# Second attention of a two-layer kernel: heads in four padded 32-row groups, loaded by two transfers

## The chip, the cores and the metric

The kernel runs on one core of a Trainium2 chip. The metric is the time of one execution on the device, in microseconds (us); the time before is 1831.64 us, the median of three runs (1829.79 to 1834.75).

The engines by the names that profile and code use: PE is TensorE's matmul, PEld its weight load, DVE is VectorE, ACT ScalarE, POOL GpSimd, SP the sync engine, on whose queue most DMAs are issued.

## The reference

Two layers, each an attention-like stage and a mixture of experts, on x of shape (4, 1024, 128). The stage that is changed is the attention of the second layer. Per batch of 1024 rows it has 16 heads of 8 values; queries, keys and values are the same projection p:

```
p = einsum('bsd,ed->bse', x, Wv) + bv            # (4, 1024, 128)
p = p.reshape(b, s, 16, 8).transpose(0, 2, 1, 3)
q = k = v = p
scores = einsum('bhqd,bhkd->bhqk', q, k) / sqrt(8)
attn = softmax(scores, axis=-1)
out = einsum('bhqk,bhkd->bhqd', attn, v)         # then @ Wo + bo
```

In the kernel's input the batch is viewed so that a sequence is 1024 long (B = 4, N = 1024). The first layer (linear and grouped attention, then 64 experts of which 8 count per row) and the second layer's experts (8, of which 2 count) come before and after it and are computed as before.

## The kernel before

The program runs its stages one after the other: first attention (to about 222 us), first experts (to 645), a preparation of the second attention (to 722), the second attention (to 1532), second experts.

**Precision.** The scores are products of p with itself in split form: p = PH + PL, where PH is p rounded to fp32r and PL the rest, and p·p is taken as PH·PH + PH·PL + PL·PH. So a head of 8 values needs 24 contraction rows. `TB` = 512 is the width of a matmul, `HG` = 4 heads are a group of heads, `NG` = 16 groups in all, `DK` = 8.

**Preparation.** A loop over the four batches normalises x, projects it, and makes PF (L841), PH (L1031, ScalarE) and PL (L844). `store_halves(b)` (L404) writes PH and PL of a batch to the DRAM tensors `phd` and `pld`. PF of a batch waits until the stores of the batches before it have landed (L840, semaphore `ph_w`). After the first batch SP loads group 0 by `load_lr(0, 0)`.

**L and R.** For each of two parities there is L (128 partitions, four slices of N columns, one per head) and R (128 partitions, N columns). R holds all four heads' 96 rows, three blocks of 32. L's slice j holds head j's rows and zeros elsewhere, so that a contraction over 96 rows gives the head's scores alone. GpSimd zeroes L once (L511), and SP copies ones into two rows per slice (L394); those rows meet two rows of R with the negated row maxima, high and low part, so the contraction of the scores has 104 rows. `load_lr` (L396) issues 3 transfers into R and 12 into L per group.

**The loop of the second attention.** TensorE's program is `group` (L1331): per group of heads 16 chunks k, each 128 keys against 512 queries for four heads. A chunk has:
- four `scores` matmuls (L1298), two into PA and two into PB;
- four or five slots (`pslot`, L1315): 66 per group, of which 64 are maxima (L1325) for what comes later, and two are transposes of the collected maxima (L1329). They rotate over three PSUM banks (`slot_bank`), and a slot waits for VectorE's reduction of the slot three before it (L1320);
- `products` (L1302): four products of the exponentials with VA, each fp32 and so two matmul instructions in the trace, into four groups of 32 output partitions of one bank.

The order is fixed by `cuts`: one slot, scores of the first pair, one slot, scores of the second pair, one or two slots, the products, one slot. VectorE reduces every maximum (L861), and from 32 of them makes the negated maximum (L864), whose transpose it splits (L869, L871). SP then stores both halves and loads them into R (`maxima`, L418 to L426). ScalarE takes the exponentials (L1047), 1024 columns at a time, and copies the sums out (L1052), which `store_out` (L428) stores. Before the loop come 49 slots by themselves (`PRO`).

SP's queue in the loop, per group: wait for the previous group's products, `load_lr` for the next group, `maxima` of half 1, `store_out` of half 0, `maxima` of half 0 of the next group, `store_out` of half 1. At the kernel's start the queue holds x, the constants, the weights of the first experts (L348 to L350), and then, in the loop over batches, the copy QQ<-QA (L354), which L1171 of the first attention needs.

Of the kernel before, what the change touches and what calls it, by code (L numbers as in the profile page):

```python
# [10 lines left out]
F32 = mybir.dt.float32  # L11
R32 = mybir.dt.float32r

P = 128
# [5 lines left out]
def shape_constants(N, QK):  # L20

    half = QK // 2
    pos = np.arange(N, dtype=np.float32)
    inv = (np.float32(10000.0) ** (-np.arange(half, dtype=np.float32) / np.float32(half))).astype(np.float32)
    ang = (pos[:, None] * inv[None, :]).astype(np.float32)
    sin, cos = np.sin(ang).astype(np.float32), np.cos(ang).astype(np.float32)
    heads = P // QK
    cos_t = np.tile(np.concatenate([cos, cos], 1).T, (heads, 1))
    sin_t = np.tile(np.concatenate([-sin, sin], 1).T, (heads, 1))
    return {  # L30
        "c_cos": cos_t.astype(np.float32),
        "c_sin": sin_t.astype(np.float32),
        "c_ident": np.eye(P, dtype=np.float32),

    }


def build_program(nc, a, out):
# [33 lines left out]
    MR = 3 * HG * DK  # L72
# [6 lines left out]
    with ctx:  # L79
# [5 lines left out]
        v2 g0p g1p g0 g1 lkt lk kvp kv st tb att ot0 ot1 og0 og1 yp y y_var y_std yn yw yb xr wu_h  # L85
# [139 lines left out]
        L = [sb("attn1b", f"L{i}", [P, HG, N], R32) for i in range(2)]  # L225
# [9 lines left out]
        ONE = nc.alloc_sbuf_tensor_at("ONE", [P, N], R32, offset=base + 54 * KB + 32 * KB)  # L235
# [29 lines left out]
        pld = nc.dram_tensor("pld", [NG * 32, N], F32)  # L265
        od = nc.dram_tensor("od", [NG * HG, 32, N], F32)
# [42 lines left out]
        def nth(n=0, c=0):  # L309

            return n + (c + 1)
# [22 lines left out]
        def _(sp):  # L334
# [16 lines left out]

            with sp.Fori(0, B) as b:
                sp.wait_ge(sem["qr"], nth(b))
                sp.dma_start(QQ[64:96, :], QA[0:32, :]).then_inc(sem["qqd"], 16)  # L354
                sp.wait_ge(sem["cwt"], nth(b))
                sp.dma_start(gd[:, bass.ds(b * N, N)], CWT[:, bass.ds(b * N, N)]).then_inc(sem["gd_w"], 16)
# [32 lines left out]
            sp.wait_ge(sem["l_zero"], nth(0, 2))  # L389


            for par in range(2):
                for j in range(HG):
                    sp.dma_start(L[par][MR + j:MR + 2 * HG:HG, j, :].bitcast(F32), ONE[0:2, :].bitcast(F32)).then_inc(sem["lr"], 16)  # L394

            def load_lr(g, par):  # L396
                for r, (l, q) in enumerate(((phd, phd), (phd, pld), (pld, phd))):
                    sp.dma_start(R[par][HG * DK * r:HG * DK * (r + 1), :].bitcast(F32),
                                 q[bass.ds(g * 32, 32), :]).then_inc(sem["lr"], 16)
                    for j in range(HG):  # L400
# [14 lines left out]
            sp.wait_ge(sem["ph_w"], 32 * B + 16)  # L415
            sp.wait_ge(sem["gs"], nth(0, B - 1))

            def maxima(g, half, par, slot):  # L418
# [6 lines left out]
                sp.dma_start(R[par][MR:MR + 2 * HG, TB * half:TB * half + TB].bitcast(F32),  # L425
                             md[half][par].rearrange("x j q -> (x j) q")).then_inc(sem["m_r"], 16)  # L426
# [68 lines left out]
        def _(pool):  # L495
# [15 lines left out]
            for t, v in ((L[0], 0.0), (L[1], 0.0), (ONE, 1.0)):  # L511
                pool.memset(t[:].bitcast(F32), v).then_inc(sem["l_zero"], 1)
# [11 lines left out]
            pool.wait_ge(sem["l_zero"], nth(0, 4))  # L524
# [65 lines left out]
        def _(dve):  # L590
# [262 lines left out]
            def slot(x, idx, g, par):  # L853
# [5 lines left out]
                if kind == "max":  # L859
                    half, c4, j, h = u // 32, (u % 32) // 8, (u % 8) // 2, u % 2  # L860
# [63 lines left out]
        def _(act):  # L924
# [129 lines left out]
            act.wait_ge(sem["lr"], 16 * (2 * HG + 15))  # L1054
# [56 lines left out]
        def _(pe):  # L1111
# [179 lines left out]
            def scores(g, k, par, pair):  # L1291

                half, kc = k // 8, k % 8
                if kc == 0 and pair == 0:
                    pe.wait_ge(sem["m_r"], g * 32 + 16 * (half + 1))
# [19 lines left out]
            def pslot(x, idx, g, par):  # L1315
# [5 lines left out]
                if kind == "max":  # L1321
                    if u == 0:
                        pe.wait_ge(sem["lr"], (g + ahead) * (15 * 16) + 16 * (2 * HG + 15))
                    c, j, h = u // 8, (u % 8) // 2, u % 2
                    mm(mb, L[gp][0:MR, j, P * c:P * c + P], R[gp][0:MR, TB * h:TB * h + TB],  # L1325
# [137 lines left out]
```

## Time and profile before

| what | before |
|---|---|
| three runs, median (lowest to highest) | 1831.64 us (1829.79 to 1834.75) |
| the profiled execution, its own time | 1828.42 us |
| span in that profile | 1826.6 us |
| PE busy | 1686.6 us, 92% |
| PEld busy | 1085.5 us, 59% |
| DVE busy | 1425.6 us, 78% |
| ACT busy | 1092.3 us, 60% |
| POOL busy | 309.7 us, 17% |
| mean granted clock of TensorE | 0.949 |

How to read it: the shares of busy time are means over stages with different limits, so each stage is read by itself. The granted clock is given as a share of 2.4 GHz: 1.00 is 2.4 GHz, 0.50 is 1.2 GHz. A row of the timeline has the start in us, the time in us, engine, line, operation, what is written and read, the shape (for a matmul contraction rows * output partitions, then the streamed operand), and xN if N neighbours are merged; in brackets the engine's idle time before it and what ended it. A row of the windows has the stretch, its length, busy time of PE, PEld, DVE, ACT and POOL with the number of instructions, then the granted clock, the DMA share and GB/s. A row of DMA issues has count, size and the median time to landing.

### The profile page before, as it was taken

What the parts mean: (1) busy time and instruction counts of PE and PEld (TensorE: products, weight loads), DVE (VectorE), ACT (ScalarE), POOL (GpSimd) and SP (SyncE); (2) the same over time, 40 slices, a digit from 0 to 9 for tenths busy, and PEclk for the clock granted to TensorE, in tenths of its full rate; (3) what the DMA queues carried; (4) which work ended last, traced back from release to release, by engine and by line L of the source; (5) the groups of instructions that cost most, each with busy time, mean ns of one, the idle gap of its engine ahead of it and who ended that gap; (6) DMA issues with size and microseconds to landing.
All of it is one profiled execution on the core that took longest, in us unless ns stands there. A gap on an engine that the chain in (4) does not pass through costs nothing.

```text
span 1826.6 us, 30717 instructions
## 1 busy us (share of the span) xinstructions
PE 1686.6 (92%) x7976; PEld 1085.5 (59%) x7976; DVE 1425.6 (78%) x2708; ACT 1092.3 (60%) x1458; POOL 309.7 (17%) x190
## 2 busy tenths in 40 slices
PE   4686779999999956999999999999999999999998
PEld 4564558767767645555555555555555554777776
DVE  5878689888888877888888888888888881666666
ACT  2222358777777733366666666666666667555555
POOL 0221200000000033200000000000000002777786
PEclk8878879999999967699999999999999999999999
DMA  6000168888899831010100001001101102233321
GB/s 188 9 6 9 26 146 161 170 163 165 164 168 164 157 113 72 19 31 31 30 24 21 22 30 30 30 30 30 30 24 30 30 13 63 82 82 86 84 82 53
DMA packets 98491, 131.05 MB, mean 72 GB/s; under 512 B 35760, under 2 KB 46328, under 8 KB 98056
## 3 DMA queue, kind: packets, MB, share of 16 engines
q1 hardware_dynamic: 89232, 113.77, 28.1%
q10 hardware_dynamic: 9216, 16.78, 3.1%
q8 instruction: 18, 0.29, 0.1%
q14 instruction: 25, 0.20, 0.0%
HBM read 113.25 MB, written 16.65 MB: 71 GB/s over the span
## 4 chain that ended last, share of the span: by engine, by line
PE 57%; DVE 1%; issue 1%; DMA 0%; POOL 0%; ACT 0%; POOLq 0%; DVEq 0%; SPq 0%; ACTq 0%
PE PD L1311 14%; PE PC L1325 11%; PE PA L1298 7%; PE PB L1298 7%; PE PD L1325 4%; PE PC L319 2%; PE PC L321 1%; PE PB L319 1%; PE PC L320 1%; PE PB L321 1%; PE PB L320 1%; PE PA L321 1%; PE PA L319 1%; PE PA L320 1%; DVE MX L861 1%
## 5 line engine op out<-in xcount | busy, mean ns | idle before, releaser
L861 DVE TENSOR_REDUCE MX<-PC 128x1 f32<-128x512 f32 x704 | 459.5, 683 | 102.6 <-PE PC L1325 102.6
L1047 ACT ACTIVATE EX<-PA 128x1024 f32<-128x1024 f32 x256 | 262.0, 1023 | 285.2 <-PE PA L1298 256.6
L1325 PE MATMUL PC<-R,L 96*128 96x512 f32 x704 | 297.0, 447 | 2.2 <-ACT GTT L1039 2.0
L1311 PE MATMUL PD<-EX,VA 128*32 128x512 f32 x2048 | 273.6, 606 | 0.6 <-ACT EX L1047 0.6
L1047 ACT ACTIVATE EX<-PB 128x1024 f32<-128x1024 f32 x256 | 260.5, 1018 | 0.2 <-PE PB L1298 0.2
L1325 PEld LDWEIGHTS PC<-R,L 96*128 96x128 f32 x704 | 128.6, 193 | 181.4 <-DVE MX L861 162.8
L559 POOL TENSOR_TENSOR HF<-AH,GB 128x512 f32<-128x512 f32 x128 | 209.5, 1640 | 156.5 <-DVE AH L904 156.2
L861 DVE TENSOR_REDUCE MX<-PD 128x1 f32<-128x512 f32 x320 | 218.0, 681 | 19.0 <-PE PD L1325 19.0
L767 DVE TENSOR_TENSOR HF<-SU,GB 128x512 f32<-128x512 f32 x256 | 176.9, 691 | 59.2 <-DMA GB<-gd 38.4
L997 ACT ACTIVATE HH<-HF 128x512 fp32r<-128x512 f32 (+1 forms) x264 | 165.4, 627 | 44.1 <-DVE HF L767 41.1
L904 DVE SCALAR_TENSOR_TENSOR AH<-PB,COL,S 128x512 f32<-128x512 f32 x128 | 95.9, 750 | 117.9 <-ACT S L1092 111.5
L747 DVE TENSOR_TENSOR HL<-HF,HH 128x512 fp32r<-128x512 f32 (+1 forms) x264 | 180.6, 684 | 1.0 <-ACT HH L997 0.2
L1298 PE MATMUL PA<-R,L 104*128 104x512 f32 x512 | 163.6, 400 | 0.0
L1298 PE MATMUL PB<-R,L 104*128 104x512 f32 x512 | 162.2, 398 | 0.0
L1325 PE MATMUL PD<-R,L 96*128 96x512 f32 x320 | 136.7, 427 | 0.0
L319 PE MATMUL PC<-HH,WDH 128*128 128x512 f32 (+1 forms) x264 | 115.4, 437 | 20.2 <-DVE HL L747 12.1
L1010 ACT ACTIVATE SU<-PA 128x512 f32<-128x512 f32 x176 | 105.0, 597 | 42.4 <-PE PA L321 40.4
L1074 ACT ACTIVATE HH<-HF 128x512 fp32r<-128x512 f32 x128 | 80.9, 632 | 75.3 <-POOL HF L559 74.3
L529 POOL COPY VA<-V 128x256 f32 (+1 forms) x16 | 6.4, 400 | 693.8 <-PE PD L1311 693.8
L1298 PEld LDWEIGHTS PA<-R,L 104*128 104x128 f32 x512 | 96.7, 191 | 29.9 <-ACT EX L1047 8.2
L1092 ACT ACTIVATE S<-PA,COL 128x512 f32<-128x512 f32 x128 | 87.5, 684 | 41.9 <-PE PA L321 37.9
L1298 PEld LDWEIGHTS PB<-R,L 104*128 104x128 f32 x512 | 97.3, 191 | 24.8 <-ACT EX L1047 2.4
(238 smaller groups left out, 2726.2 us busy)
## 6 DMA issues: line engine op xcount, KB each, us to landing
GB<-gd SPq DMA_DIRECT2D x512, 128.0 KB, 6.4
GB<-gd ACTq DMA_DIRECT2D x64, 256.0 KB, 3.3
od<-OSB SPq DMA_DIRECT2D x32, 256.0 KB, 2.1
R<-phd SPq DMA_DIRECT2D x32, 128.0 KB
L<-phd SPq DMA_DIRECT2D x128, 32.0 KB
WUL_RAW<-in_w_up SPq DMA_DIRECT2D x1, 2080.0 KB, 10.0
X<-in_x SPq DMA_DIRECT2D x4, 512.0 KB, 7.7
W1R<-in_w SPq DMA_DIRECT2D x2, 1024.0 KB
```

What stands on the lines that cost most here:

```text
L319: nc.tensor.matmul(out, w[0], x[0], start=start, stop=False)
L559: pool.tensor_tensor(HF1[p % 4][:], AH[p % 2][:], GB1[e % GBS1][:], ALU.mult).then_inc(sem["hf1"], 1)
L747: tt(HL[u % 3][0:M, :], HF[u % 3][0:M, :], HH[u % 3][0:M, :], ALU.subtract).then_inc(sem["lo"], 1)
L767: tt(HF[p % 3][:], SU[p % 2][:], GB[p % GBS][:], ALU.mult).then_inc(sem["hf"], 1)
L861: nc.vector.tensor_reduce(MX[gp][:, half, j, c4, h:h + 1], mb, AX.X, ALU.max).then_inc(sem["red"], 1)
L904: nc.vector.scalar_tensor_tensor(out=AH[p % 2][:], in0=bank(2 + p % 2), scalar=COL1[:, 2 + p:3 + p], in1=S1[p % 2][:], op0=ALU.add, op1=AL ...
L997: fn(HH[u % 3][0:M, :], HF[u % 3][0:M, :], copy).then_inc(sem["hi"], 1)
L1010: fn(SU[p % 2][0:M, :], bank(p % 3)[0:M, :], ACT.Silu).then_inc(sem["silu"], 1)
L1047: fn(EX1[(2 * k + pair) % 4][:], (PA, PB)[pair][:], ACT.Exp, scale=SCALE).then_inc(sem["exq"], 1)
L1298: last = mm((PA, PB)[pair][:, TB * jj:TB * jj + TB], L[par][0:MR + 2 * HG, 2 * pair + jj, P * kc:P * kc + P], R[par][0:MR + 2 * HG, TB * h ...
L1311: last = mm(bank(7)[32 * j:32 * j + 32, :], VA[par][:, kc, j, :], EX1[(2 * k + j // 2) % 4][:, TB * (j % 2):TB * (j % 2) + TB], start=(kc ...
L1325: mm(mb, L[gp][0:MR, j, P * c:P * c + P], R[gp][0:MR, TB * h:TB * h + TB], start=True, stop=True).then_inc(sem["mx"], 1)
```

## The change

L becomes a tensor of 128 partitions and N columns, like R. Both have four groups of 32 partitions, one per head: rows 0 to 23 the three thirds of 8 rows, rows 24 to 29 zero in L and R, rows 30 and 31 ones in L and the two parts of the negated maximum in R. Scores contract the head's 32 rows, maxima the first 30.

Both are put together in DRAM. New tensors `lsc` and `rsc` hold 32 rows for each of the 64 heads. Their last 8 rows are filled once, at the start of the program, from a constant, by two transfers on SP's queue behind the weights. In `store_halves`, after the store of a batch's halves has landed, six DRAM to DRAM transfers per batch place the thirds. `load_lr` is then one transfer into L and one into R. The ones and GpSimd's zeroing of L are left out, as is ScalarE's wait for the first load; the maxima go back into R by two transfers with a step of 32 partitions instead of one. The order of the maxima inside eight is changed: the head is now the fastest index, not the half.

```diff
-    MR = 3 * HG * DK
+    MR = 30
+    HR = 32
...
-        L = [sb("attn1b", f"L{i}", [P, HG, N], R32) for i in range(2)]
+        L = [sb("attn1b", f"L{i}", [P, N], R32) for i in range(2)]
...
+            for i, scratch in enumerate((lsc, rsc)):
+                sp.dma_start(scratch[:, 3 * DK:32, :], a["c_pad"][8 * i:8 * i + 8, :].unsqueeze(0).to_broadcast([NG * HG, 8, N])
+                             ).then_inc(sem["pad"], 16)
...
-            sp.wait_ge(sem["l_zero"], nth(0, 2))
-            for par in range(2):
-                for j in range(HG):
-                    sp.dma_start(L[par][MR + j:MR + 2 * HG:HG, j, :].bitcast(F32), ONE[0:2, :].bitcast(F32)).then_inc(sem["lr"], 16)
             def load_lr(g, par):
-                for r, (l, q) in enumerate(((phd, phd), (phd, pld), (pld, phd))):
-                    sp.dma_start(R[par][HG * DK * r:HG * DK * (r + 1), :].bitcast(F32),
-                                 q[bass.ds(g * 32, 32), :]).then_inc(sem["lr"], 16)
-                    for j in range(HG):
-                        rows = slice(HG * DK * r + DK * j, HG * DK * r + DK * j + DK)
-                        sp.dma_start(L[par][rows, j, :].bitcast(F32), l[bass.ds(g * 32 + j * DK, DK), :]).then_inc(sem["lr"], 16)
+                for dst, scratch in ((L, lsc), (R, rsc)):
+                    sp.dma_start(dst[par][:].bitcast(F32), scratch[bass.ds(g * HG, HG), :, :].rearrange("h r n -> (h r) n")
+                                 ).then_inc(sem["lr"], 16)
...
+                sp.wait_ge(sem["ph_w"], b * 32 + 48)
+                for scratch, thirds in ((lsc, (phd, phd, pld)), (rsc, (phd, pld, phd))):
+                    for r, third in enumerate(thirds):
+                        sp.dma_start(scratch[bass.ds(b * (P // DK), P // DK), DK * r:DK * r + DK, :],
+                                     third[bass.ds(b * P, P), :].rearrange("(h d) n -> h d n", d=DK)).then_inc(sem["lr_w"], 16)
             store_halves(0)
-            sp.wait_ge(sem["ph_w"], 32 + 16)
+            sp.wait_ge(sem["pad"], 32)
+            sp.wait_ge(sem["lr_w"], 96)
             load_lr(0, 0)
             with sp.Fori(0, B - 1) as i:
                 store_halves(i + 1)
-            sp.wait_ge(sem["ph_w"], 32 * B + 16)
+            sp.wait_ge(sem["lr_w"], 96 * B)
...
-                sp.dma_start(R[par][MR:MR + 2 * HG, TB * half:TB * half + TB].bitcast(F32),
-                             md[half][par].rearrange("x j q -> (x j) q")).then_inc(sem["m_r"], 16)
+                for x in range(2):
+                    sp.dma_start(R[par][MR + x:P:32, TB * half:TB * half + TB].bitcast(F32),
+                                 md[half][par, x]).then_inc(sem["m_r"], 16)
...
-            for t, v in ((L[0], 0.0), (L[1], 0.0), (ONE, 1.0)):
-                pool.memset(t[:].bitcast(F32), v).then_inc(sem["l_zero"], 1)
...
-                    half, c4, j, h = u // 32, (u % 32) // 8, (u % 8) // 2, u % 2
+                    half, c4, h, j = u // 32, (u % 32) // 8, (u % 8) // 4, u % 4
...
-                    last = mm((PA, PB)[pair][:, TB * jj:TB * jj + TB], L[par][0:MR + 2 * HG, 2 * pair + jj, P * kc:P * kc + P],
-                              R[par][0:MR + 2 * HG, TB * half:TB * half + TB], start=True, stop=True)
+                    rows = slice(32 * (2 * pair + jj), 32 * (2 * pair + jj) + HR)
+                    last = mm((PA, PB)[pair][:, TB * jj:TB * jj + TB], L[par][rows, P * kc:P * kc + P],
+                              R[par][rows, TB * half:TB * half + TB], start=True, stop=True)
...
-                    c, j, h = u // 8, (u % 8) // 2, u % 2
-                    mm(mb, L[gp][0:MR, j, P * c:P * c + P], R[gp][0:MR, TB * h:TB * h + TB],
+                    c, h, j = u // 8, (u % 8) // 4, u % 4
+                    mm(mb, L[gp][32 * j:32 * j + MR, P * c:P * c + P], R[gp][32 * j:32 * j + MR, TB * h:TB * h + TB],
```

## Rows read from the trace of the kernel before

**Rows 1.** The page's chain that ended last, by line.

```profile
PE PD L1311 14%; PE PC L1325 11%; PE PA L1298 7%; PE PB L1298 7%; PE PD L1325 4%; PE PC L319 2%; PE PC L321 1%; PE PB L319 1%; PE PC L320 1%; PE PB L321 1%; PE PB L320 1%; PE PA L321 1%; PE PA L319 1%; PE PA L320 1%; DVE MX L861 1%
```

**Rows 2.** Windows: a steady stretch of the second attention.

```profile
1150.00:1300.00 150.00, 150.00 (x790) 77.61 (x790) 125.35 (x214) 98.45 (x104) 1.20 (x3) 1.00 0.10 31
```

**Rows 3.** Timeline of one steady chunk.

```profile
1105.61 0.19 PEld L1325 LDWEIGHTS PD<-R,L 96*128 96x128 f32 x1 [0.84 <-DVE MX L861]
...
1106.15 0.69 DVE L861 TENSOR_REDUCE MX<-PD 128x1 f32<-128x512 f32 x1 [0.58 <-PE PD L1325]
1106.18 0.63 PE L1298 MATMUL PA<-R,L 104*128 104x512 f32 x2
...
1107.35 0.40 PE L1325 MATMUL PD<-R,L 96*128 96x512 f32 x1
...
1107.68 1.06 PE L1311 MATMUL PD<-EX,VA 128*32 128x512 f32 x8
...
1108.68 0.30 PEld L1325 LDWEIGHTS PC<-R,L 96*128 96x128 f32 x2 [0.84 <-DVE MX L861]
```

**Rows 4.** Timeline of SP: stores of sums one group of heads apart.

```profile
1100.38 0.36 SPq L431 DMA_DIRECT2D od<-OSB  x1
...
1149.45 0.36 SPq L431 DMA_DIRECT2D od<-OSB  x1
```

**Rows 5.** Timeline of PE in the first attention: 32-row transposes and products.

```profile
39.99 0.46 PE L1165 MATMUL PA<-IDN,QA 32*128 32x32 f32 x5 [2.02 <-DVE V L650]
40.24 0.37 PE L1171 MATMUL PD<-QQ,QA 32*128 32x128 f32 x1
```

**Rows 6.** Timeline ahead of the attention's loop: a reduce and the weight load it releases.

```profile
727.71 0.68 DVE L861 TENSOR_REDUCE MX<-PD 128x1 f32<-128x512 f32 x1
...
728.45 0.29 PEld L1325 LDWEIGHTS PD<-R,L 96*128 96x128 f32 x1 [0.31 <-DVE MX L861]
```

**Rows 7.** Timeline of the first chunk, at a granted clock of 0.50.

```profile
755.80 0.63 PE L1325 MATMUL PC<-R,L 96*128 96x512 f32 x1
...
756.36 1.94 PE L1311 MATMUL PD<-EX,VA 128*32 128x512 f32 x8
...
758.23 0.29 PEld L1325 LDWEIGHTS PC<-R,L 96*128 96x128 f32 x1 [1.66 <-issue]
...
758.39 0.34 PEld L1325 LDWEIGHTS PD<-R,L 96*128 96x128 f32 x1
...
759.06 0.69 DVE L861 TENSOR_REDUCE MX<-PC 128x1 f32<-128x512 f32 x1 [1.90 <-PE PC L1325]
```

**Rows 8.** Windows: the slots ahead of the loop, its first scores, its first steady chunks.

```profile
722.20:751.20 29.00, 28.79 (x49) 13.96 (x50) 28.21 (x50) 1.65 (x2) 21.29 (x8) 0.50 0.07 13
751.20:756.30 5.10, 5.10 (x12) 3.15 (x10) 2.61 (x5) 3.22 (x4) 0.00 (x0) 0.50 0.41 119
...
759.70:770.00 10.30, 10.30 (x54) 5.51 (x52) 8.36 (x15) 6.43 (x7) 0.00 (x0) 1.00 0.00 0
```

**Rows 9.** Third batch: window of L1171 alone, timeline of L1177, window of all behind.

```profile
145.65:149.05 3.40, 3.40 (x16) 3.40 (x16) 0.50 0.00 0
...
149.36 3.90 PE L1177 MATMUL PA<-V,LK 128*32 128x256 f32 x11
...
152.10:156.00 3.90, 3.44 (x14) 1.32 (x12) 3.66 (x27) 1.60 (x2) 0.00 (x0) 1.00 0.00 0
```

**Rows 10.** Preparation: DMA issues of the halves' stores; timeline of SP and DVE.

```profile
phd<-PH SPq DMA_DIRECT2D x4, 512.0 KB, 2.7
...
689.87 0.39 SPq L407 DMA_DIRECT2D phd<-PH  x1
...
701.59 1.92 DVE L841 TENSOR_SCALAR PF<-PB,COL 128x1024 f32<-128x1024 f32 x1
```

**Rows 11.** Start of the kernel: a window, and timeline of SP.

```profile
20.00:24.00 4.00, 4.00 (x27) 3.92 (x25) 1.34 (x1) 1.39 (x2) 2.02 (x2) 1.00 0.95 405
...
37.61 0.60 SPq L354 DMA_DIRECT2D QQ<-QA  x1
```

More of the change, by code:

```diff
@@ L33, in shape_constants @@
         "c_ident": np.eye(P, dtype=np.float32),
+        "c_pad": np.repeat(np.float32([0.0, 1.0, 0.0]), [6, 2, 8])[:, None] * np.ones((1, N), np.float32),
     }
@@ L84, in build_program @@
         z_std z xt xf xth xtl zt zf zth ztl aff sig bi cs cst cwt qp qs qa qb qr v1p v2p vb1 vb2 v1
-        v2 g0p g1p g0 g1 lkt lk kvp kv st tb att ot0 ot1 og0 og1 yp y y_var y_std yn yw yb xr wu_h
+        v2 g0p g1p g0 g1 lkt lk kvp kv st tb att ot0 ot1 og0 og1 yp y y_var y_std yn yw yb xr lr_w pad wu_h
         wu_l wd_h wd_l up silu hf hi lo gd_w down yt ytp d_x e_var e_std exn ext exf exth extl lg
@@ L233, in build_program @@
         ML = [sb("attn1", f"ML{i}", [HG * 4, P], R32) for i in range(2)]
-        ONE = nc.alloc_sbuf_tensor_at("ONE", [P, N], R32, offset=base + 54 * KB + 32 * KB)
         F1 = E1 * 2 * P
@@ L265, in build_program @@
         pld = nc.dram_tensor("pld", [NG * 32, N], F32)
+        lsc = nc.dram_tensor("lsc", [NG * HG, 32, N], F32)
+        rsc = nc.dram_tensor("rsc", [NG * HG, 32, N], F32)
         od = nc.dram_tensor("od", [NG * HG, 32, N], F32)
@@ L523, in _ @@
                 pool.memset(t[:], 1.0).then_inc(sem["l_zero"], 1)
-            pool.wait_ge(sem["l_zero"], nth(0, 4))
+            pool.wait_ge(sem["l_zero"], nth(0, 1))
             def value_columns(g, par):
@@ L1052, in out_half @@
                 fn(OSB[k // 8][:], bank(7), copy).then_inc(sem["osb"], 1)
-            act.wait_ge(sem["lr"], 16 * (2 * HG + 15))
             exps(0, 0)
@@ L1294, in scores @@
                 if kc == 0 and pair == 0:
-                    pe.wait_ge(sem["m_r"], g * 32 + 16 * (half + 1))
+                    pe.wait_ge(sem["m_r"], g * 64 + 32 * (half + 1))
                 pe.wait_ge(sem["exq"], nth_free(g * 32, 2 * (k - 1) + pair))
                 for jj in range(2):
-                    last = mm((PA, PB)[pair][:, TB * jj:TB * jj + TB], L[par][0:MR + 2 * HG, 2 * pair + jj, P * kc:P * kc + P],
-                              R[par][0:MR + 2 * HG, TB * half:TB * half + TB], start=True, stop=True)
+                    rows = slice(32 * (2 * pair + jj), 32 * (2 * pair + jj) + HR)
+                    last = mm((PA, PB)[pair][:, TB * jj:TB * jj + TB], L[par][rows, P * kc:P * kc + P],
+                              R[par][rows, TB * half:TB * half + TB], start=True, stop=True)
                 last.then_inc(sem["sc"], 1)
@@ L1322, in pslot @@
                     if u == 0:
-                        pe.wait_ge(sem["lr"], (g + ahead) * (15 * 16) + 16 * (2 * HG + 15))
-                    c, j, h = u // 8, (u % 8) // 2, u % 2
-                    mm(mb, L[gp][0:MR, j, P * c:P * c + P], R[gp][0:MR, TB * h:TB * h + TB],
+                        pe.wait_ge(sem["lr"], (g + ahead) * 32 + 32)
+                    c, h, j = u // 8, (u % 8) // 4, u % 4
+                    mm(mb, L[gp][32 * j:32 * j + MR, P * c:P * c + P], R[gp][32 * j:32 * j + MR, TB * h:TB * h + TB],
                        start=True, stop=True).then_inc(sem["mx"], 1)
```

## Prediction

> **What bounds the kernel now.** I read the page first, then the windows with the granted clock, the timeline of one steady chunk of the second attention, and last the places where 32-row operands already run. The page's chain of waits ends mostly on TensorE's products (L1311), maxima (L1325) and scores (L1298) [rows 1]. In the steady attention TensorE is busy for all of 150 us, VectorE for 125 and ScalarE for 98, at a granted clock of 1.00 [rows 2]. The reader is to see the repeating chunk: two scores take 0.63 us and one matmul of that size 0.40, so neighbours start 0.23 us apart, one behind the other; then eight products start within 1.00 us (1107.68 to 1108.68) [rows 3]. A group of heads, 16 chunks, takes 49.07 us from one store of its sums to the next [rows 4]: 3.067 us a chunk. TensorE's throughput sets it.
>
> **The tile edit.** Maxima go from 96 to 30 contraction rows and scores from 104 to 32, with 512 columns as before. Neighbours sit in different 32-row groups of the array. Fewer rows alone shorten nothing, as the columns stay; a gain must come from overlap. One place shows it: 32-row transposes on partitions 96 to 127 (L1165) are still running when products on partitions 64 to 95 (L1171) start at 40.24 us, and five of the transposes are through within 0.46 us, 0.09 each [rows 5]. No row has 512-column ones overlapping, so I bound a chunk's 8.125 tiles (four scores, 66 slots in 16 chunks) from both sides: 0.09 us each, 0.7 us, and 0.23 each, 1.9 us as now. I take overlap across groups, as the only row on it shows. Here the Trainium skill ("TensorE: Matmul & The Clock Gate", Part 3, on packing small matmuls) gives a speed-up of 3.07 for four row tiles of 512 columns; by it, as an estimate, the 1.9 us would be 0.6. The sum doesn't use it.
>
> With overlap another chain comes last. The maxima rotate over three PSUM banks and a chunk has four of them, so the one ahead of the products needs the bank of the one right behind the previous products. At a clock of 1.00: from that first one's weight load to its reduce 0.54 us (1105.61 to 1106.15); the reduce 0.69; its release 0.06 (727.71 + 0.68 to 728.45) [rows 6]; the last one's weights 0.11 (two loads take 0.30, one 0.19) and from its start to the products 0.33 (1107.35 to 1107.68); products 1.00 [rows 3]. Sum 2.73 us instead of 3.067.
>
> At a clock of 0.50 the same terms are 0.83 (758.23 to 759.06), 0.69, 0.06, 0.16 (758.23 to 758.39), 0.56 (755.80 to 756.36) and 1.87 (756.36 to 758.23) [rows 7]. Sum 4.17 us.
>
> **Which clock.** This decides the sign. The stage is entered at 1.2 GHz: the first 49 slots, where TensorE waits for VectorE, stand at 0.50. So does 751.20 to 756.30, where TensorE has hardly a gap but runs only maxima of 96 and scores of 104 rows. Only behind the first products, with their 128 rows (they start at 756.36), do rows show 1.00, which is 2.4 GHz [rows 7, 8]. More telling is 145.65 to 149.05: all 3.40 us are filled by L1171's 32-row matmuls, at 0.50. Then L1177 follows, with 128 rows and only 32 output columns, and from 152.10 the clock is 1.00 [rows 9]. So back-to-back 32-row work did not bring the clock up where 128-row work then did. In the new chunk everything but 1.87 us of products is such work, and thinner, as it waits for the bank chain. I take it that the stage stays at 1.2 GHz.
>
> Counts: 15 groups of 16 chunks and the first four of the last have maxima, 244 chunks. (4.17 - 3.067) x 244 = +269 us. The last 12 have only scores and products; there the products' 1.87 - 1.00 counts: +10 us.
>
> **The loads.** Per group of heads, 15 transfers of 768 KB in all become two of 512 KB each. Neither is waited for in the steady stage. A 512 KB store of halves lands in 2.7 us [rows 10], so two of that size should be in by some 6 us, ahead of slot 16, 3.9 chunks on (10.6 us at the shortest chunk). Zero; if late, group by group. The maxima return by two strided transfers instead of one: one more issue on SP, 0.36 us by the store's row [rows 4], twice a group. Scores need them 2.4 chunks behind the slot, 6.5 us at the shortest, against four short steps on VectorE, SP and the queue. Hidden; without that cover 0.36 x 32 = 12 us. Leaving out POOL's zeroing and the L<-ONE loads brings nothing: what follows waits for the normalised input.
>
> **Set-up.** Two padding transfers of 2.1 MB each queue on SP behind the weights and ahead of QQ<-QA, issued at 37.61 us and needed by L1171 at 40.24 [rows 5, 11]. At the 405 GB/s of 20 to 24 us [rows 11], 4.2 MB take 10 us, at half that 21, and I let them start at 31: QQ lands between 41 and 54. L1171, and VectorE behind it, wait 0 to 14 us; I take 6, nearer the low end, since both sides of these transfers are long rows. In the preparation, six DRAM to DRAM transfers (3.1 MB) per batch enter SP's queue between the stores of one batch and the next, 8 to 15 us at the same rates; VectorE's PF (L841) waits for the previous batch's store, issued at 689.87 against PF at 701.59 [rows 10], so a store behind these transfers may come late. SP also holds the first load of L and R, the later stores and the first maxima behind its wait. 0 to 15 us; I take 4, as a slack of some 9 us (701.59 less 689.87 and 2.7) covers most.
>
> **Sum.** 1828.4 (the profiled execution) + 269 + 10 + 6 + 4 = 2117.4 us. The median of the three runs lies 3.2 us above that execution, so the forecast is 2121.
>
> **Rivals.** (1) The clock rises behind the first products, as now, and holds: TensorE still runs 1.0 us of full-height products in every 2.73, and overlapping row groups may count together. For it: [rows 8]. Against: [rows 9]. (2.73 - 3.067) x 244 = -82, set-up +10: 1756, median 1760. It is also where the skill's speed-up, named above, would lead if the clock stayed as it is.
>
> (2) The clock goes up and down within the stage, as the forecast's reason and rival (1)'s are close: between the two times, 1800 to 2080, middle 1940.
>
> (3) Tiles don't overlap and the clock is low. One tile is then 0.46 us (0.56 less the 0.10 by which 0.33 exceeds 0.23): 8.125 x 0.46 + 0.16 + 0.10 + 1.87 = 5.87 us a chunk, +684: about 2530. It decides once neighbours in different groups start a full matmul apart. For it: no row of 512-column overlap; against: [rows 5].
>
> (4) Nothing of it acts: no overlap, high clock, 3.067 us a chunk, set-up +10: 1842.
>
> **Numbers.** Forecast 0.54, (1) 0.25, (2) 0.13, (3) 0.04, (4) 0.04. The forecast's own range, with set-up from 0 to 29 and 0.1 us a chunk either way, is 2085 to 2165. Without (1) it would hold only about 0.65, so the range reaches to it: 1745 to 2160. About 0.3% is what a measurement of this kernel can tell from no change. Faster: (1) and a sliver of (2), 0.27; within 0.3%: 0.02; slower: the rest, 0.71.
>
> **What would show it.** A granted clock near 0.5 to the end of the attention; eight products in 1.87 us; chunks of 4.2 us; neighbours in different row groups less than 0.2 us apart; longer idle time of VectorE ahead of L861; QQ<-QA landing later; PF of later batches later. With the clock at 1.00 the forecast is wrong in that step, and the chunk should be 2.7 us. If neighbours stay 0.23 or 0.46 us apart, it is wrong in the step on overlap. If the clock is low but the chunk is not near 4.2, the bank chain was not what came last.

## The result and the profile after

| | kernel before | changed kernel |
|---|---|---|
| executions | 4 | 4 |
| median | 1831.37 us | 1791.9 us |
| lowest and highest | 1829.79, 1834.75 us | 1788.36, 1857.66 us |
| profiled execution, its span | 1828.4, 1826.6 us | 1791.51, 1789.7 us |
| mean granted clock of TensorE in it | 0.949 | 0.921 |

The ratio is 0.9776, with a 95% interval of 0.9753 to 0.9798: faster by 2.2%, where the forecast said slower. The interval rests on three of the four executions; the fourth, 1857.66 us, has a mean granted clock of 0.871 where the others have 0.920 to 0.923. The experiments show that this spread belongs to the changed kernel.

The steady stretch of the second attention, by windows with busy time of PE, PEld, DVE, ACT and POOL, then granted clock, DMA share and GB/s. It answers to [rows 2]:

```profile
1150.00:1300.00 150.00, 134.26 (x886) 50.04 (x885) 139.15 (x240) 109.44 (x116) 1.20 (x3) 1.00 0.12 42
```

TensorE is no longer full (134 of 150 us, before 150) and VectorE is fuller (139, before 125). The timeline of one steady chunk answers to [rows 3]:

```profile
1105.77 0.18 PEld L1327 LDWEIGHTS PC<-R,L 30*128 30x128 f32 x1 [0.64 <-DVE MX L863]
...
1106.20 1.06 PE L1313 MATMUL PD<-EX,VA 128*32 128x512 f32 x8
...
1107.20 0.49 PE L1327 MATMUL PC<-R,L 30*128 30x512 f32 x1
...
1107.20 0.50 PE L1327 MATMUL PD<-R,L 30*128 30x512 f32 x1
...
1107.21 0.73 PE L1300 MATMUL PA<-R,L 32*128 32x512 f32 x2
1107.57 0.18 PEld L1327 LDWEIGHTS PC<-R,L 30*128 30x128 f32 x1
...
1107.66 0.49 PE L1300 MATMUL PB<-R,L 32*128 32x512 f32 x2
1107.73 0.69 DVE L863 TENSOR_REDUCE MX<-PC 128x1 f32<-128x512 f32 x1 [0.21 <-PE PD L1327]
...
1108.90 1.06 PE L1313 MATMUL PD<-EX,VA 128*32 128x512 f32 x8
```

Two maxima and a score, in three row groups, start within 0.01 us. Seven tiles of 512 columns start between 1107.20 and 1107.66, where seven of them took 7 x 0.23 = 1.6 us in a row before. Then TensorE waits: the fourth maximum (1105.77) has stood 0.64 us for the reduce that empties its bank, and the products start 0.43 us behind it. The stores of the sums give a whole group of heads; they answer to [rows 4] (timeline of SP):

```profile
1105.42 0.37 SPq L435 DMA_DIRECT2D od<-OSB  x1
...
1149.40 0.37 SPq L435 DMA_DIRECT2D od<-OSB  x1
```

43.98 us in place of 49.07. But that is not so from the start. Windows of the slots, of the loop's first stretch and of the rest; they answer to [rows 8]:

```profile
735.40:764.20 28.80, 27.88 (x52) 13.04 (x53) 28.11 (x49) 1.76 (x2) 21.21 (x8) 0.51 0.49 164
764.20:855.20 91.00, 83.97 (x350) 23.04 (x349) 55.66 (x96) 44.14 (x47) 0.40 (x1) 0.50 0.09 30
855.20:1469.60 614.40, 546.93 (x3595) 201.89 (x3594) 569.73 (x976) 448.25 (x474) 5.21 (x13) 1.00 0.11 36
```

For 91 us the loop runs at 0.50, then at 1.00 to its last dozen chunks, which begin with another 3.4 us at 0.50. The timeline from the last chunks at 0.50 to the first at 1.00:

```profile
845.31 0.79 PE L1327 MATMUL PC<-R,L 30*128 30x512 f32 x2
...
846.88 0.79 PE L1327 MATMUL PC<-R,L 30*128 30x512 f32 x1 [0.35 <-DVE MX L863]
...
849.47 0.79 PE L1327 MATMUL PC<-R,L 30*128 30x512 f32 x1
...
851.76 1.94 PE L1313 MATMUL PD<-EX,VA 128*32 128x512 f32 x8
853.63 0.38 PE L1331 MATMUL PD<-IDN,MN 128*16 128x128 f32 x1
853.94 0.79 PE L1327 MATMUL PC<-R,L 30*128 30x512 f32 x1
...
854.80 0.64 PE L1327 MATMUL PD<-R,L 30*128 30x512 f32 x1
855.38 1.06 PE L1313 MATMUL PD<-EX,VA 128*32 128x512 f32 x8
```

A chunk at 0.50 takes 849.47 - 845.31 = 4.16 us and holds a wait of 0.35 us for the reduce. The rise comes 1.6 us behind a slot that turns maxima (L1331), where this wait is missing: the last maximum ahead of the products (854.80) starts without a wait.

The 2.70 us that are named below as the chunk are the ordinary one (products at 1106.20 and 1108.90). The mean over a group of heads, with its two turns, is 43.98 / 16 = 2.75.

**Where the time went.** The loop goes from 780.7 us (751.3 to 1532.0) to 729.6 (764.2 to 1493.8): -51.1. In it 15.25 groups gain 5.09 each, 78 us, and the stretch at 0.50 gives back 91.0 x (1 - 2.70/4.16) = 32 us. Of the other 5 us about half is the kernel before's own low stretch behind its first products (to 759.7), the rest lies ahead of the first products and in the last twelve chunks. Ahead of the loop 12.9 us are lost, behind it 1.3. Together -36.9, the difference of the spans.

### The profile page after: what moved, and what is told of

It reads as the page before. It is cut to its first block, busy times and chain, and to the rows that moved or that the text cites. A ratio compares the mean times of both kernels' runs of the same rounds, so it can differ in the third digit from the quotient of the medians.

```text
span 1789.7 us, 30388 instructions
## 1 busy us (share of the span) xinstructions
PE 1568.3 (88%) x7976; PEld 920.7 (51%) x7976; DVE 1419.0 (79%) x2708; ACT 1090.7 (61%) x1458; POOL 301.7 (17%) x187
## 4 chain that ended last, share of the span: by engine, by line
PE 51%; DVE 12%; SPq 12%; issue 5%; DMA 2%; ACT 2%; POOL 0%; DVEq 0%; ACTq 0%; POOLq 0%
PE PD L1313 15%; SPq L375 12%; PE PC L1327 11%; DVE MX L863 10%; PE PD L1327 4%; PE PC L321 3%; PE PC L323 2%; PE PC L322 2%; PE PA L321 2%; PE PA L323 2%; PE PA L322 2%; PE PB L321 2%; PE PB L323 2%; PE PB L322 2%; DMA GB<-gd 1%
## 5 line engine op out<-in xcount | busy, mean ns | idle before, releaser
L1327 PE MATMUL PC<-R,L 30*128 30x512 f32 x704 | 303.4, 525 | 62.2 <-DVE MX L863 60.1
L1313 PE MATMUL PD<-EX,VA 128*32 128x512 f32 x2048 | 292.0, 644 | 0.7 <-ACT EX L1049 0.6
L1327 PEld LDWEIGHTS PC<-R,L 30*128 30x128 f32 x704 | 118.7, 195 | 317.5 <-DVE MX L863 302.8
L1327 PE MATMUL PD<-R,L 30*128 30x512 f32 x320 | 169.1, 529 | 13.2 <-DVE MX L863 10.3
L1300 PE MATMUL PA<-R,L 32*128 32x512 f32 x512 | 172.3, 491 | 0.9 <-ACT EX L1049 0.7
L1300 PE MATMUL PB<-R,L 32*128 32x512 f32 x512 | 141.1, 512 | 1.1 <-ACT EX L1049 1.1
L321 PE MATMUL PC<-HH,WDH 128*128 128x512 f32 (+1 forms) x264 | 116.0, 439 | 23.7 <-DVE HL L749 15.8
L1327 PEld LDWEIGHTS PD<-R,L 30*128 30x128 f32 x320 | 62.5, 195 | 84.0 <-DVE MX L863 71.4
L322 PE MATMUL PC<-HL,WDH 128*128 128x512 f32 (+1 forms) x264 | 104.5, 396 | 0.0
```

Of the source, the lines that this page charges most:

```text
L321: nc.tensor.matmul(out, w[0], x[0], start=start, stop=False)
L322: nc.tensor.matmul(out, w[0], x[1], start=False, stop=False)
L1300: last = mm((PA, PB)[pair][:, TB * jj:TB * jj + TB], L[par][rows, P * kc:P * kc + P], R[par][rows, TB * half:TB * half + TB], start=True, ...
L1313: last = mm(bank(7)[32 * j:32 * j + 32, :], VA[par][:, kc, j, :], EX1[(2 * k + j // 2) % 4][:, TB * (j % 2):TB * (j % 2) + TB], start=(kc ...
L1327: mm(mb, L[gp][32 * j:32 * j + MR, P * c:P * c + P], R[gp][32 * j:32 * j + MR, TB * h:TB * h + TB], start=True, stop=True).then_inc(sem["m ...
```

## The experiments

The second theory was: overlap is real, the bank chain sets the chunk, and what is left is the clock, low from the loop's start until some event lifts it. Runs named together here shared one chip and the kernel before: the first three had it at 1818.8 us, the next four at 1821.7, the next three at 1820.4, the last two at 1827.8. Diffs are against the changed kernel.

**1. Extra work between the slots**

```diff
             for idx in range(PRO):
                 pslot(idx, (idx, "pro"), 0, 0)
+                for cols in (TB, TB // 2):
+                    mm(bank(7)[:, 0:cols], L[0][:, P:2 * P], L[0][:, 0:cols], start=True, stop=True)
```

> Edit: behind each of the 49 slots ahead of the second attention TensorE runs two extra full-height matmuls (128 contraction rows, 512 and 256 columns) into the bank of the sums, which the first products overwrite; nothing of the result changes. Theory (the only loss left against 2.70 us a chunk is the clock with which the stage is entered; with overlap the stage holds 2.4 GHz once it is there): granted clock 1.00 at the loop's start, chunks of 2.70 us from the first, (4.16 - 2.70) x 22 chunks = 32 us less than the changed kernel: about 1760 us. Rival (32-row work can't hold the clock from its own strength, it rose at 855 us by chance of place): the clock falls back to 0.50 within the first chunks and the time is 1785 to 1800. Second rival (the extra matmuls hold back the slots at 0.50): slots 29 us longer, and 1790 to 1820.

Measured 1828.91 us (median of four, 1798.48 to 1885.49): above all three, though the extras did hold back the slots, as the second rival said, by 51 us and not by 29. The timeline of PE in the slots, and windows of the slots and of the loop up to the rise:

```profile
742.12 0.79 PE L1327 MATMUL PC<-R,L 30*128 30x512 f32 x1
742.84 1.01 PE L1353 MATMUL PD<-L 128*128 128x512 f32 x2
743.78 0.79 PE L1327 MATMUL PD<-R,L 30*128 30x512 f32 x1
```

```profile
716.40:796.10 79.70, 79.70 (x149) 37.92 (x150) 33.93 (x51) 1.24 (x2) 21.26 (x8) 0.50 0.18 60
796.10:887.00 90.90, 83.90 (x350) 23.04 (x349) 54.30 (x93) 44.04 (x47) 0.40 (x1) 0.50 0.06 19
```

A slot with its extras takes 1.66 us (742.12 to 743.78), though the three matmuls hold 1280 columns, 1.16 us at this clock (ten of 512 columns, back to back, take 4.63 us in experiment 12). The other 0.5 us go, by their place in the rows, with the two changes between 32-row and full-height matmuls. The slots took 79.7 us in place of 28.8, shown busy throughout, and the clock stayed at 0.50. Then the loop ran for 90.9 us at 0.50, just as without the extras, and rose at the same slot. So TensorE can be shown busy for all of a stretch without a rise of the clock.

**2. All heads in one row group**

```diff
-                    rows = slice(32 * (2 * pair + jj), 32 * (2 * pair + jj) + HR)
+                    rows = slice(0, HR)
...
-                    mm(mb, L[gp][32 * j:32 * j + MR, P * c:P * c + P], R[gp][32 * j:32 * j + MR, TB * h:TB * h + TB],
+                    mm(mb, L[gp][0:MR, P * c:P * c + P], R[gp][0:MR, TB * h:TB * h + TB],
```

> Edit: every maximum and every score reads partitions 0 to 29 and 0 to 31 (the first head's), so that all sit in one row group of the array; counts, columns, loads, reduces and products are as in the changed kernel, only the values of the other three heads are lost. Theory (the gain is overlap across row groups): neighbours start 0.23 us apart as before, the warm chunk is 3.07 us again; if the clock rises as early as before, 1792 - 32 + (3.07 - 2.70) x 244 = 1850 us; if it stays at 0.50 the chunk is 5.9 us and the time about 2530. Rival (the gain comes from the loads, two transfers per group of heads in place of fifteen): no change from the changed kernel, 1792.

Measured 2459.5 us, ratio 1.3525 (1.3494 to 1.3555). The window of the whole loop:

```profile
748.10:2165.20 1417.10, 1415.97 (x4080) 665.83 (x4078) 676.23 (x1071) 541.49 (x543) 5.64 (x14) 0.50 0.05 18
```

The clock never rises, with products of 128 rows in every chunk and TensorE busy for 1416 of 1417 us; the chunk is 5.57 us where 5.9 was expected. The loads are those of the changed kernel, so its gain doesn't come from them alone.

**3. Padding transfers later**

```diff
-            for i, scratch in enumerate((lsc, rsc)):
-                sp.dma_start(scratch[:, 3 * DK:32, :], ...).then_inc(sem["pad"], 16)
-            with sp.Fori(0, B) as b:
-                ...
+            queries(0)
+            for i, scratch in enumerate((lsc, rsc)):
+                sp.dma_start(scratch[:, 3 * DK:32, :], ...).then_inc(sem["pad"], 16)
+            with sp.Fori(0, B - 1) as i:
+                queries(i + 1)
```

> Edit: the two padding transfers of 2.1 MB are issued behind the first batch's QQ<-QA and gd store, where the DMA engines are idle, not ahead of them. Theory: they cost the set-up what the first batch loses, 7 us at L1172's first matmul (47.4 against 40.2): it starts at 40 again, the first attention ends at 223 to 226, and the time is 7 to 10 us below the changed kernel, 1782 to 1785 if the clock rises at the same point of the loop. Rival: the transfers then delay the later batches or the wait is absorbed by the first experts' gate loads: 1789 to 1795.

Measured 1759.10, 1782.22, 1819.06 and 1820.64 us at mean clocks of 0.934, 0.913, 0.881 and 0.883; the median, 1800.64, says nothing of an edit worth 8 us. The trace of the 1820.64 does. QQ<-QA is waited for no longer: its reader starts at 39.8 us (47.4 in the changed kernel) and the first attention ends at 222.3 (232.5). The loop was at 0.50 for 258.5 us (738.5 to 997.0). Timeline of PE at that rise:

```profile
992.75 0.79 PE L1331 MATMUL PC<-R,L 30*128 30x512 f32 x1 [0.35 <-DVE MX L867]
993.48 1.94 PE L1317 MATMUL PD<-EX,VA 128*32 128x512 f32 x8
995.34 0.38 PE L1335 MATMUL PD<-IDN,MN 128*16 128x128 f32 x1
...
997.16 1.07 PE L1317 MATMUL PD<-EX,VA 128*32 128x512 f32 x8
```

Again right behind a turn of maxima, the eighth of the loop and not the third.

**4. The changed kernel again**

> The changed kernel itself, without an edit, to see how its executions spread. Theory (the rise of the clock falls on one of the turns of maxima, L1331, two per group of heads, by a chance of place, and each us that the loop stays at 0.50 costs 1 - 2.70/4.16 = 0.35 us): the times lie on one line with the granted clock, between about 1775 and 1860 us on a chip whose kernel before takes 1819 to 1831, in steps of some 10 to 12 us (half a group at 0.50 is 33 us), and the lowest mean clock goes with the longest time. Rival (the one long execution of 1857.66 us was a disturbance): five executions of six agree within 0.3%.

Measured 1774.77, 1775.75, 1776.09, 1830.20, 1832.81 and 1843.15 us, at mean clocks of 0.924, 0.925, 0.924, 0.882, 0.879 and 0.873. They lie on one line as expected, but in two clusters and not in even steps. The profiled execution (1774.77) has the loop at 0.50 from 751.7 to 842.8 us, 91.1 again, and the rise 1.7 us behind the third turn. The median of all six is 0.990 of the kernel before's; the three shorter ones alone give 0.9748 (0.9731 to 0.9765).

**5. A shorter reduce**

```diff
-                    nc.vector.tensor_reduce(MX[gp][:, half, j, c4, h:h + 1], mb, AX.X, ALU.max)
+                    nc.vector.tensor_reduce(MX[gp][:, half, j, c4, h:h + 1], mb[:, 0:TB // 2], AX.X, ALU.max)
```

> Edit: VectorE's reduce of each maximum (L863) takes 256 of the 512 columns, so half of the keys are left out of the maxima; all matmuls stay. Theory (the bank chain sets the chunk: the fourth maximum waits for the reduce of the first): the chain gets shorter by the part of 0.69 us that the reduce loses, an estimated 0.25 to 0.3, so the warm chunk goes from 2.70 to about 2.42 us, and as TensorE then waits less also at 0.50, the clock rises sooner in the loop than behind 91 us; in all about 1700 to 1730 us on a chip whose kernel before takes 1819. Rival (TensorE's or ScalarE's throughput sets 2.70): the chunk stays at 2.65 to 2.70.

Measured 1692.40 and 1745.36 us, on both sides of the 1700 to 1730 expected. The groups of VectorE from 1000 to 1200 us and the windows of the loop's start in the trace of the latter:

```profile
L863 DVE TENSOR_REDUCE MX<-PC 128x1 f32<-128x256 f32 x222 | 86.6, 419 | 59.1 <-PE PC L1327 36.2 <-PE PD L1327 22.7
```

```profile
748.10:778.30 30.20, 29.03 (x122) 8.24 (x122) 11.12 (x30) 15.64 (x17) 2.37 (x2) 0.50 0.10 36
778.30:798.80 20.50, 18.47 (x127) 6.30 (x124) 12.63 (x37) 15.97 (x17) 0.00 (x0) 1.00 0.05 16
798.80:949.00 150.20, 147.03 (x619) 39.81 (x619) 61.77 (x168) 77.16 (x82) 1.21 (x3) 0.50 0.09 31
```

The reduce goes from 0.68 to 0.42 us, -0.26, and the chunk from 2.70 to 2.43 (at 0.50 from 4.16 to 3.89), -0.27: the bank chain sets the chunk, and one for one. The clock rose after 30 us, and not behind a turn. But it fell again at 798.80. Timeline around that:

```profile
797.36 0.50 PE L1327 MATMUL PD<-R,L 30*128 30x512 f32 x1
...
799.20 0.79 PE L1300 MATMUL PA<-R,L 32*128 32x512 f32 x2 [1.34 <-DMA R<-md]
```

Here the scores wait for the returning maxima, TensorE stands for 1.34 us (from 797.86), the clock falls within this wait, and the loop is at 0.50 for the next 150. The wait comes only this once: from 949.0 the same short chunks run at 1.00 for 474 us without another of its kind. So the cover of the maxima's return is thin rather than gone, and that the wait is what brought the clock down is argued from its place.

**6. A dense block ahead of the loop**

```diff
                 pslot(idx, (idx, "pro"), 0, 0)
+            for _ in range(16):
+                mm(bank(7), L[0][:, P:2 * P], L[0][:, 0:TB], start=True, stop=True)
             pe.wait_ge(sem["gt"], nth(0, 3))
```

> Edit: between the last slot ahead of the attention's loop and the first scores TensorE runs 16 full-height matmuls back to back (128 contraction rows, 512 columns, 0.43 us each at 0.50) into the bank of the sums, which the first products overwrite; nothing of the result changes. In the run before, extra matmuls between the slots were each held up by the switch to and from 32-row work, and the clock stayed at 0.50. Theory: this block costs 4 to 7 us, the clock is at 1.00 when the loop starts or within the block, and the loop holds it: chunks of 2.70 us from the first; executions within 1% of each other, about 1750 to 1765 us on a chip whose kernel before takes 1819. Rival (the loop cannot hold 2.4 GHz from its start and falls back to 0.50 within a few chunks): 1785 to 1860 with the spread of the changed kernel, plus 7.

Measured 1746.24 us, ratio 0.9589 (0.9575 to 0.9603), all four executions between 1745.40 and 1748.88, just below the 1750 to 1765 expected. Timeline of PE, and the window of the loop:

```profile
747.71 6.14 PE L1353 MATMUL PD<-L 128*128 128x512 f32 x16
753.78 0.50 PE L1300 MATMUL PA<-R,L 32*128 32x512 f32 x2
...
755.40 0.50 PE L1300 MATMUL PA<-R,L 32*128 32x512 f32 x2 [0.89 <-ACT EX L1049]
```

```profile
753.80:1451.50 697.70, 621.07 (x4080) 227.04 (x4079) 624.02 (x1069) 513.88 (x543) 5.64 (x14) 1.00 0.10 34
```

The clock rises in the block, at 752.5, and holds to the loop's end. The loop takes 697.7 us, 31.9 less than the 729.6 above: the 32 worked out there for the stretch at 0.50.

**7. The block and the padding later** (the edits of 6 and 3)

> Edit: the block of 16 full-height matmuls ahead of the loop, and the padding transfers behind the first batch's QQ<-QA. Theory: the two add up: 7 us below the kernel with the block alone, about 1743 to 1757 us on a chip whose kernel before takes 1819 (ratio 0.958 to 0.966), and no execution above 1775. Rival: as for the block alone, the clock falls back, 1780 to 1850.

Measured 1745.00 us, ratio 0.9580 (0.9567 to 0.9592), five executions between 1743.66 and 1746.87. The loop starts 6.4 us sooner than with the block alone (747.4 against 753.8), but the median is only 1.2 us lower. In the profiled execution 0.8 us go in the loop and 3.3 behind it, where the clock is at 0.50 from 1456.2 to 1463.0. The sum of the two edits was expected at 7 and is not reached; how it is with the other executions stays open.

**8. The block, all heads in one row group** (the edits of 6 and 2)

> Edit: the block of 16 full-height matmuls ahead of the loop, and every maximum and score reads partitions 0 to 29 and 0 to 31, so that all sit in one row group (the values of three heads are lost). Question: whether 32-row work without overlap can hold the clock once it is up. Theory (only overlapping row groups count together; one group does not): the clock falls back to 0.50 within a few chunks, chunks of 5.57 us as in the run with one row group and no block, about 2440 to 2460 us. Rival (it only could not bring the clock up, but holds it): chunks of 3.07 to 3.2 us, 1746 + (3.07 - 2.70) x 244 = 1836 to 1870 us.

Measured 1844.13 us in a single execution, inside the rival's range. Timeline of PE:

```profile
1108.71 0.72 PE L1327 MATMUL PC<-R,L 30*128 30x512 f32 x2
1109.27 0.62 PE L1300 MATMUL PA<-R,L 32*128 32x512 f32 x2
1109.73 0.39 PE L1327 MATMUL PD<-R,L 30*128 30x512 f32 x1
...
1110.76 1.06 PE L1313 MATMUL PD<-EX,VA 128*32 128x512 f32 x8
```

The clock is 1.00 from 752.1 to 1509.8 us, with no overlap at all: chunks of 3.05 us, as before the change. So 32-row work in one row group, which could not bring the clock up in 1417 us, holds it for 757 once it is there. The fall at 1509.8 comes behind the last turn of maxima, and from there to its end the loop, now with scores and products alone, is at 0.50. My theory fell: to raise the clock and to keep it are two things. The run is also the change without its overlap: at the high clock the loads and the thinner tiles bring nothing by themselves, and the time is 1.3% above the kernel before's, with the block, the set-up and the slow last chunks in it.

**9. The block, heads in two row groups**

```diff
-                    rows = slice(32 * (2 * pair + jj), 32 * (2 * pair + jj) + HR)
+                    rows = slice(32 * jj, 32 * jj + HR)
...
-                    mm(mb, L[gp][32 * j:32 * j + MR, P * c:P * c + P], R[gp][32 * j:32 * j + MR, TB * h:TB * h + TB],
+                    i = j % 2
+                    mm(mb, L[gp][32 * i:32 * i + MR, P * c:P * c + P], R[gp][32 * i:32 * i + MR, TB * h:TB * h + TB],
```

> Edit: the same block, and the heads in two row groups (partitions 0 to 31 and 32 to 63) in place of four, so that neighbours can overlap in pairs (values of two heads are lost). Theory (the gain in time comes from overlap, and the bank chain, not the number of groups, sets 2.70 us): with a tile of 0.23 us and pairs side by side the eight tiles of a chunk take about 1 us beside 1.0 of products, so the chunk stays at 2.70 to 2.80 us if the clock holds, 1746 to 1775 us. Rival (half of the overlap is too little for the clock): it falls back to 0.50 and the chunk is 4.2 to 4.6 us, 2110 to 2210 us.

Measured 1748.78 us (one execution), chunks of 2.70. Two groups give as much as four, since the bank chain and not TensorE sets the chunk.

**10. The block, eight loads**

```diff
                 for dst, scratch in ((L, lsc), (R, rsc)):
-                    sp.dma_start(dst[par][:].bitcast(F32), scratch[bass.ds(g * HG, HG), :, :].rearrange("h r n -> (h r) n")
+                    for j in range(HG):
+                        sp.dma_start(dst[par][32 * j:32 * j + 32, :].bitcast(F32), scratch[bass.ds(g * HG + j, 1), :, :].rearrange("h r n -> (h r) n")
...
-                        pe.wait_ge(sem["lr"], (g + ahead) * 32 + 32)
+                        pe.wait_ge(sem["lr"], (g + ahead) * 128 + 128)
```

> Edit: the same block, four heads in four row groups, and L and R of a group of heads loaded by eight transfers of 128 KB in place of two of 512 KB; the bytes are the same. Theory (the loads are hidden, so that the count of transfers is worth nothing): within 3 us of the kernel with the block alone, ratio to the kernel before 0.957 to 0.961. Rival (SP's queue or the landing of L and R is on the path by now, since six more issues of 0.36 us stand ahead of the maxima's return): up to 6 x 0.36 x 15 = 32 us more, 1778.

Measured 1742.07, 1750.58, 1764.16 and 1767.13 us at mean clocks of 0.951, 0.945, 0.936 and 0.931; ratio 0.9673 (0.9627 to 0.9718), neither theory's. In the trace (1742.07) the loop takes 699.2 us against 697.7, so in this one, the shortest, the transfers are hidden. The longer executions have the lower clock, but no trace shows where. Nine executions with the same block and two loads lie within 5.2 us, so the eight loads may well have a part in it; open.

**11. The block in the kernel before**

> Edit: the kernel before (heads on 96 and 104 rows, fifteen loads per group of heads) with the block of 16 full-height matmuls ahead of the attention's loop. Theory (the block is worth what the clock's low stretch at the loop's start costs, and the kernel before leaves it behind 8 us, at its first products): first chunks at 1.00 save some 3 us, the block costs 6: ratio 1.000 to 1.004. Rival (the block speeds any version of this loop, by tens of us): ratio below 0.99.

Measured ratio 1.0011 (1.0001 to 1.0021), as expected: the block alone is worth nothing there. Its loop takes 777.6 us with the clock at 1.00 throughout, so at equal clock the change is worth 777.6 - 697.7 = 79.9 us.

**12. A block of ten** (experiment 7 with 10 matmuls for 16)

> Edit: the block cut from 16 to 10 matmuls, the padding transfers behind the first batch's QQ<-QA. With 16 the clock rose behind some eleven of them. Theory (the rise needs TensorE filled with full-height work for a stretch of which the place is left to chance): in some executions ten are too few, the loop starts at 0.50 and these take 20 to 90 us longer; the others take 1741 to 1744 us on a chip whose kernel before takes 1820. Rival (ten suffice always): all executions at 1741 to 1745.

Measured 1746.38, 1801.47, 1803.10 and 1858.07 us. Windows of the block, of the time at 1.00 and of what follows, in the 1803.10, and the timeline of PE:

```profile
747.30:752.00 4.70, 4.70 (x15) 3.27 (x14) 1.03 (x2) 0.00 (x0) 0.00 (x0) 0.50 0.52 213
752.00:755.40 3.40, 2.33 (x15) 0.96 (x19) 1.53 (x3) 2.91 (x4) 0.00 (x0) 1.00 0.02 5
755.40:909.00 153.60, 142.43 (x596) 37.92 (x588) 94.13 (x161) 73.39 (x78) 0.80 (x2) 0.50 0.06 22
```

```profile
747.31 4.63 PE L1357 MATMUL PD<-L 128*128 128x512 f32 x10
...
753.57 0.50 PE L1304 MATMUL PA<-R,L 32*128 32x512 f32 x2 [0.88 <-ACT EX L1053]
```

Ten did bring the clock up, at 752.0, but behind it the first scores wait 0.88 us for exponentials and the clock is down again at 755.4, for 153.6 us; it rises behind the fifth turn. Some executions are long, as expected, by 55 to 112 us in place of 20 to 90, but in this trace the mechanism differs from the one expected: the clock was up and fell. The wait by itself doesn't tell the two blocks apart, as 16 matmuls are followed by the same one, 0.89 us (experiment 6). What differs is that the sixteen run on for 1.3 us behind the rise (752.5 to 753.8), while the ten end with it.

## Why the prediction was wrong

**Overlap and chunk: right.** Neighbours in different row groups start within 0.01 us. The ordinary chunk at 1.00 was worked out at 2.73 us and is 2.70; at 0.50 at 4.17, and is 4.16. The forecast took it for every chunk and left out what the turns add, 0.05 us on the mean. That the bank chain sets it is shown by experiment 5 (-0.26 us of reduce, -0.27 of chunk) and 9. The speed-up of 3.07 that the Trainium skill gives ("TensorE: Matmul & The Clock Gate", Part 3) is about what the tiles by themselves show here: seven start within 0.46 us in place of 1.4. The chunk gains only 0.37 of 3.07 us, as the chain ends later.

**The step "Which clock" failed**, at "I take it that the stage stays at 1.2 GHz". It did so for 91 us and not for 730, and with it fell the term of +269 us: the loop measured 51 us less than before. [Rows 9] was read rightly for what it shows: experiment 2 finds 32-row work in one row group at 0.50 for a whole loop. Two inferences from it were wrong. First, that four overlapping groups behave like one: in the loop with overlap the clock rose in every trace. Second, that what can't raise the clock can't hold it: experiment 8 holds 1.00 without overlap. In experiments 2 and 8, which differ in the block alone, the same matmuls kept the level at which the loop was entered, in 8 up to its last chunks.

**What lifts it** was in none of the cases. The loop's rises from its rhythm at 0.50 came 1.5 to 1.7 us behind a turn of maxima in six traces (the third turn in three of them, the fifth, seventh and eighth in one each), where TensorE is spared its 0.35 us at the bank. A seventh, in experiment 5, came at an ordinary chunk of a loop with a shorter reduce. That the missing wait is the cause is argued from this, since no run moved a turn. It can't be the whole cause, as the loop of experiment 2 has turns and hardly a wait and never rises. And there is a rival that no run parts from it: the turn is itself a full-height matmul (128 rows, 0.38 us) right behind the products, so that the full-height stretch is longer there. Why one execution takes the third turn and another the eighth stays open. So does what a loop without full-height products would do: a version with products of 32 rows gave no result.

**The rivals.** (1) was the mechanism's size: it reckoned -82 us for the loop at 1.00, and the runs at equal clock give -79.9. Its 1760 us needs the block, though; the changed kernel alone, 1791.9, lies between it and the 1800 at which (2) began, as its clock rises late and then holds. (3), no overlap at a low clock, is experiment 2: 2459 us against 2530, as a lone tile at 0.50 is cheaper than the 0.46 us taken. (4), no overlap at a high clock, is experiment 8: chunks of 3.05 us against 3.067. That its 1844.13 us meet the 1842 is chance, as its kernel before is 11 us faster and it has the block and the slow last chunks on top.

**Loads.** Zero, as forecast, in the traces of experiments 8 and 10. The cover of the maxima's return was priced at 12 us for the extra issues if it went. In experiment 5 it was missed once, by 1.34 us, and the 150 us at 0.50 that followed were the dearer part by far.

**Set-up.** The wait for QQ<-QA was put at 6 us, from a range of 0 to 14. Timeline of the changed kernel; it answers to [rows 5, 11]:

```profile
38.10 0.58 SPq L360 DMA_DIRECT2D QQ<-QA  x1
...
47.44 2.92 PE L1172 MATMUL PD<-QQ,QA 32*128 32x128 f32 x12 [6.30 <-DMA QQ<-QA]
```

QQ lands at 47.4, inside the 41 to 54 forecast, 7.2 us late, and the first attention ends 9.8 us later; experiment 3 takes all of it back. The first experts took 427.9 us here and 422.8 before, but 412.6 to 421.9 in the eleven other traces of the changed preparation, none with an edit there. Experiments 11 and 12, with and without the change on one chip, have 422.6 and 421.9. So the 5 us are no part of the change.

**A gain priced at nothing.** I wrote that leaving out POOL's zeroing brings nothing. Timeline of the kernel before, then of the changed one:

```profile
645.60 7.04 POOL L512 MEMSET L<- 128x4096 f32 x2 [452.91 <-DVE X L753]
645.64 3.55 DVE L783 CAST WV1H<-WV 128x128 fp32r<-128x128 f32 x1
...
651.90 0.76 DVE L574 TENSOR_SCALAR VE<-MV 128x8 f32<-128x8 f32 x1
```

```profile
660.52 0.23 DVE L785 CAST WV1H<-WV 128x128 fp32r<-128x128 f32 x1
...
663.46 0.17 DVE L576 TENSOR_SCALAR VE<-MV 128x8 f32<-128x8 f32 x1
```

Beside the memset a cast of 0.23 us takes 3.55 and a step of 0.17 takes 0.76: 3.9 us, on VectorE's path to the normalised input that all waits for. From the experts' end to PF it is 23.7 us before and 19.8 after. The rest of the preparation, put at +4, came to +2: PF of the last batch to the first slot takes 9.4 us where it took 7.7, and PF of that batch comes 0.6 later in its turn.

## What to carry to other kernels

Before pricing a stage by TensorE's clock, ask two questions apart: in what state is it entered, and what would have to happen to change that; one row of another stage answers neither. Where a loop is entered at 1.2 GHz and leaves this level at a place that changes from one execution to the next, a dense block of full-height matmuls right ahead of it (6 us here) is worth its price, if it is long enough: with 16 matmuls the time is 0.958 to 0.960 of the kernel before's in the executions of experiment 6, in place of 0.975 to 1.01 from one execution to the next. With ten, three of four executions were 55 to 112 us longer than the fourth, and with 16 and eight loads (experiment 10) they spread as well, over 25 us. Packing 32-row tiles pays only up to the next chain, here the return of a PSUM bank, and two row groups already got there.

## What was not expected of the hardware

- TensorE can be shown busy for 1416 of 1417 us and stay at 1.2 GHz all the while (experiment 2), and the same matmuls hold 2.4 GHz for 757 us when entered there (experiment 8).
- Single waits of 0.88 and 1.34 us in the loop's rhythm were followed by a fall to 0.50 that lasted 154 and 150 us (experiments 12 and 5); in experiment 6 a wait of 0.89 us was not. Every trace of the changed loop has one more wait at 1.00, ahead of the last turn (1.10 us, 0.83 in experiment 5): the clock fell within 3 us behind it in eight of eleven, for 3.4 us in most and for 44.4 in experiment 8, and not in experiments 3, 4 and 6. So a single wait of about 1 us does not decide by itself.
- A change between 32-row and full-height matmuls costs time that shows as busy: 1.66 us for 1.16 us of columns with two such changes (experiment 1).
- VectorE's cast stood for POOL's memset, 3.55 us in place of 0.23. It fits what the Trainium skill says ("SBUF — State Buffer", Who interferes with whom), that a cast in a two-port mode and a POOL instruction exclude each other on the ports they share; here the cast began 0.04 us behind the memset and ended with its first half.
